# Gate and up jobs of the FFN in halves of 256 columns, in an attention and FFN kernel

## The edit

Each gate and up job covers 256 of the 512 rows of the unit, so there are 12 such jobs instead of 6, and each of TensorE's and VectorE's instructions for them is half as wide. The jobs and VectorE's pieces stand in other steps, and the tanh of the gate stands ahead of group 28 instead of group 16.

```diff
-FFN_JOBS = [(4, "gate", 0), (5, "gate", 1), (6, "gate", 2), (12, "up", 0), (14, "up", 1), (16, "up", 2),
-            (26, "down", 0)]
-DOWN_STEPS = {20: 0, 22: 1, 24: 2, 26: 3}
+FFN_JOBS = [(step, "gate", n) for n, step in enumerate((3, 4, 5, 6, 11, 12))]
+FFN_JOBS += [(step, "up", n) for n, step in enumerate((14, 15, 16, 17, 18, 19))] + [(26, "down", 0)]
+HALF = UNIT // 2
+DOWN_STEPS = {21: 0, 22: 1, 24: 2, 26: 3}
...
-X_T_STEP, K_T_STEP, K_SPLIT_STEP, Q_T_STEP, Q_SPLIT_STEP = 1, 17, 19, 21, 25
+X_T_STEP, K_T_STEP, K_SPLIT_STEP, Q_T_STEP, Q_SPLIT_STEP = 0, 20, 22, 23, 27
...
-TANH_GATE_GROUP = 16
+TANH_GATE_GROUP = 28
...
-                w = w_ffn[:, 0 if name == "gate" else 1, arg * P:(arg + 1) * P]
-                nc.tensor.matmul(misc_ap, w, first_ws.xT, start=True, stop=True).then_inc(main.filled, 1)
+                c, some = arg // 2, slice(arg % 2 * HALF, (arg % 2 + 1) * HALF)
+                w = w_ffn[:, 0 if name == "gate" else 1, c * P:(c + 1) * P]
+                nc.tensor.matmul(misc_ap[:, 0:HALF], w, first_ws.xT[:, some], start=True, stop=True
+                                 ).then_inc(main.filled, 1)
...
-                act.wait_ge(main.free, jobs.filled("gate", HC - 1))
+                act.wait_ge(main.free, jobs.filled("gate", 2 * HC - 1))
...
+                c, some = arg // 2, slice(arg % 2 * HALF, (arg % 2 + 1) * HALF)
                 if name == "gate":
-                    nc.vector.tensor_copy(gate[:, arg, :], misc_ap).then_inc(main.free, 1)
+                    nc.vector.tensor_copy(gate[:, c, some], misc_ap[:, 0:HALF]).then_inc(main.free, 1)
                 elif name == "up":
 
                     dve.wait_ge(gate_tanh_done, u + 1)
-                    nc.vector.scalar_tensor_tensor(tanh_gate[:, arg, :], tanh_gate[:, arg, :], 1.0, gate[:, arg, :],
+                    nc.vector.scalar_tensor_tensor(tanh_gate[:, c, some], tanh_gate[:, c, some], 1.0, gate[:, c, some],
                                                    ALU.add, ALU.mult)
                     dve.drain()
-                    nc.vector.scalar_tensor_tensor(gate[:, arg, :], tanh_gate[:, arg, :], 0.5, misc_ap,
+                    nc.vector.scalar_tensor_tensor(gate[:, c, some], tanh_gate[:, c, some], 0.5, misc_ap[:, 0:HALF],
                                                    ALU.mult, ALU.mult).then_inc(main.free, 1)
```

## The program it belongs to

```python
xn = _layernorm(x, axis=-1)
# attention
qkv = (xn @ Wqkv.T + bqkv).reshape(B, S, 3, H, HD)
q, k, v = (qkv[:, :, 0], qkv[:, :, 1], qkv[:, :, 2])
q = rms_norm(q, qn_w)
k = rms_norm(k, kn_w)
...
scores = jnp.einsum('bhsd,bhtd->bhst', q, k) * scale
attn = jax.nn.softmax(scores, axis=-1)
out = jnp.einsum('bhst,bhtd->bhsd', attn, v)
...
s = out @ Wproj.T + bproj
# FFN
gate = jnp.einsum('bsd,hd->bsh', xn, wg)
up = jnp.einsum('bsd,hd->bsh', xn, wu)
h = jax.nn.silu(gate) * up
g = _silu(jnp.einsum('bsh,dh->bsd', h, wd))
x = x + s * g
```

## The kernel as it stood

| | |
|---|---|
| time, median of 3 | 591.44 us (591.0 to 592.75) |
| the profiled execution | 592.06 us, span 590.3 us |
| TensorE (PE) busy | 506.0 us (86%) |
| ScalarE (ACT) busy | 497.0 us (84%) |
| VectorE (DVE) busy | 312.0 us (53%) |
| GpSimd (POOL) busy | 64.2 us (11%) |
| chain that ended last | PE 45%, ACT 27%, DVE 13%, issue 12% |

### Profiler output for the unedited kernel

The page is one execution under the profiler, slowest core; times in us unless marked ns, Lnnn a source line. Parts: engine busy times, 40 slices in busy tenths (PEclk is TensorE's granted clock), DMA queues, the critical chain, the costliest instruction groups (busy, mean ns, idle before and its releaser), DMA issues.

```text
span 590.3 us, 9738 instructions
## 1 busy us (share of the span) xinstructions
PE 506.0 (86%) x3532; PEld 156.6 (27%) x3532; DVE 312.0 (53%) x840; ACT 497.0 (84%) x531; POOL 64.2 (11%) x161
## 2 busy tenths in 40 slices
PE   0969899989998899989998899989999888888883
PEld 0436222322222222322222222322232211121111
DVE  5886548785682738735593738736594200020002
ACT  0203799998999899998899899998999999999992
POOL 3540011000220011000130011000130000000000
PEclk9998999999999999999999999999999999999997
DMA  7038100420016200320016200230015300010000
GB/s 216 3 137 302 62 1 1 144 72 18 2 72 231 72 2 1 133 83 18 2 70 213 85 9 2 96 118 19 1 58 201 118 19 19 18 37 2 1 0 21
DMA packets 25698, 39.53 MB, mean 67 GB/s; under 512 B 2224, under 2 KB 11312, under 8 KB 25648
## 3 DMA queue, kind: packets, MB, share of 16 engines
q1 hardware_dynamic: 24064, 37.75, 18.8%
q10 hardware_dynamic: 1584, 1.12, 0.6%
HBM read 20.00 MB, written 18.87 MB: 66 GB/s over the span
## 4 chain that ended last, share of the span: by engine, by line
PE 45%; ACT 27%; DVE 13%; issue 12%; DVEq 1%; DMA 1%; ACTq 0%; POOL 0%
ACT probs L783 26%; PE heads_o L690 17%; PE scores L677 11%; PE misc L559 7%; PE misc L567 5%; DVE a_xT L859 4%; PE misc L545 4%; DVE a_xn L831 1%; DVE heads_t L958 1%; DVE post_room L954 1%; PE misc L575 1%; DVE post_room L973 1%; DMA norm_rows<-in_kn_w 1%; DVEq L864 0%; DVE rs_t L838 0%
## 5 line engine op out<-in xcount | busy, mean ns | idle before, releaser
L783 ACT ACTIVATE probs<-scores 128x1024 f32<-128x1024 f32 x512 | 480.0, 1054 | 37.5 <-PE scores L677 36.7
L690 PE MATMUL heads_o<-probs,v_ring 128*32 128x512 f32 x2048 | 272.8, 604 | 37.5 <-ACT probs L783 31.7
L677 PE MATMUL scores<-q_ring,k_ring 32*128 32x512 f32 x1024 | 129.5, 495 | 11.0 <-ACT probs L783 3.7
L677 PEld LDWEIGHTS scores<-q_ring,k_ring 32*128 32x128 f32 x1024 | 49.1, 181 | 229.2 <-ACT probs L783 201.4
L958 DVE STREAM_TRANSPOSE heads_t<-heads_o 128x512 f32<-128x512 f32 x32 | 22.9, 716 | 121.4 <-PE heads_o L690 121.4
L690 PEld LDWEIGHTS heads_o<-probs,v_ring 128*32 128x32 f32 x2048 | 40.7, 107 | 129.9 <-ACT probs L783 87.1
L859 DVE STREAM_TRANSPOSE a_full<-a_sq 32x128 f32<-32x128 f32 x192 | 58.0, 302 | 3.0
L559 PE MATMUL misc<-a_xT,w_ffn 128*128 128x512 f32 x72 | 40.5, 644 | 7.3 <-DVE post_room L973 5.3
L464 POOL TENSOR_TENSOR a_sq<-a_qk 128x1024 f32<-128x1024 f32 x6 | 11.4, 1895 | 248.5 <-DVE v_all L903 248.5
L567 PE MATMUL misc<-w_ffn,gate 128*128 128x128 f32 x192 | 31.4, 308 | 3.8 <-DVE gate L934 3.8
L489 POOL COPY v_ring<-v_all 128x32 f32<-128x32 f32 x128 | 22.5, 227 | 83.6 <-PE heads_o L690 77.6
(11 more groups left out here) (87 smaller groups left out, 254.6 us busy)
## 6 DMA issues: line engine op xcount, KB each, us to landing
q_ring<-q_rows SPq DMA_DIRECT2D x32, 256.0 KB, 4.7
k_ring<-k_rows SPq DMA_DIRECT2D x16, 512.0 KB, 5.5
q_rows<-a_parts SPq DMA_DIRECT2D x14, 512.0 KB, 3.8
k_rows<-a_parts SPq DMA_DIRECT2D x14, 512.0 KB, 3.7
x_all<-in_x SPq DMA_DIRECT2D x8, 256.0 KB, 7.5
out<-joined_x SPq DMA_DIRECT2D x8, 256.0 KB, 2.3
k_rows<-post_room SPq DMA_DIRECT2D x2, 512.0 KB, 3.9
q_rows<-post_room SPq DMA_DIRECT2D x2, 512.0 KB, 8.8
```

The source lines that it names most:

```text
L677: last = nc.tensor.matmul(scores[:, (g + j // 2) % SRING, j % 2, :], k_ring[rows, q, t * P:(t + 1) * P].bitcast(F32R), q_ring[rows, q, :]. ...
L690: last = nc.tensor.matmul(heads_o[j * VW:(j + 1) * VW, :], v_ring[:, q, t, j, :], probs[:, (2 * n + j // 2) % PRING, j % 2, :], start=t == ...
L783: nc.scalar.activation(probs[:, g % PRING, :, :], scores[:, (i * GROUPS + g) % SRING, :, :], ACT.Exp, scale=SCORE_SCALE).then_inc(probs_re ...
```

## A guess before measuring

ScalarE and TensorE were taken as close to each other where the change acts. Jobs (1.2 us) and VectorE's order (3.1 us) lose 4.3 us in six units, 26 us, taken as 22: 591.4 + 22 = 613 us, range 601 to 622.

## Timing with the edit

New time over old: 1.115, so slower.

The kernel after the change takes 660.12 us (657.83 to 661.98), against 592.02 us before on the same chip: a ratio of 1.115, 95% interval 1.1109 to 1.1191. It is 68 us slower.

What follows compares the result with a forecast made beforehand.

Steps and rivals of the forecast that it cites:

- VectorE's order at quad 2: Head matmuls of step 25: TensorE waits 3.5 us because the q transposes precede the heads of step 24; 3.1 us lost per unit.
- ScalarE's filled groups: At the wait for the heads of quad 2: ScalarE's two filled groups hide about 0.4 of TensorE's 3.5 us.
- The first gate job: Steps 4 to 10: TensorE waits one step earlier, four steps of 2.1 us replace three of 2.5: about 0.8 us more.
- The tanh and the up steps: Gate tanh (1.49 us) lands where ScalarE is the limit; alternating up steps give about 0.9 us back.
- net 1.2 us per unit: Jobs of a prepared unit: longer gate stretch and moved tanh, less what the up steps return, lose some 1.2 us.

## Looking back

### Why the prediction had the direction right and the time far too low

Forecast were 613 us, 601 to 622; measured were 660.12 us, 68 us slower instead of 22. In what follows the head matmuls are the eight of a step into `heads_o`, numbered 0 to 31 in a unit.

**The main cause.** The new order gives TensorE, which works through its list in order, up to three waits of 1.8 to 4.4 us in each prepared unit, and the work behind most of them runs at 1.2 instead of 2.4 GHz for a stretch. Three places do this: the head matmuls of quad 3 wait for VectorE to take the heads of quad 2, the scores of the next unit wait for their q load, and the first gate job waits for the transposed x and the joined output. Taken away one after the other, they gave back 22.1 us (heads taken ahead of the q transposes: 638.02 us), 21.2 us (two quads loaded ahead of the q store: 616.81 us) and 15.4 us (gate jobs from step 4 and the tanh one group later: 601.46 us), together 58.7 of the 68 us. The amounts depend on the order, since the first removal made the second wait longer (from 9.7 to 16.8 us in TensorE's waits).

**VectorE's order at quad 2: right, and right in size.** The prediction said that the last up half in step 19 pushes the transposes of k and q past the heads of quad 2 and makes TensorE wait 3.5 us. The trace has 3.61 us in unit 2, and 21.7 us in the six prepared units. It also said that ScalarE's filled groups hide 0.4 us of it and that part is caught up later. Neither showed: the head matmuls 23 and 24 started 3.7 us further apart than before (6.2 instead of 2.5 us), and nothing later in the unit was shorter than before by that amount.

**The clock: the term that was missing behind that wait.** The prediction priced a wait by its length. In the 3.4 us behind the wait the mean granted clock was 0.51 and the eight head matmuls took 1.91 us instead of 1.06; the next two intervals between head matmuls took 5.5 us together instead of 3.9. With 12 extra matmuls in the gap, so that the engine was busy and the wait for the bank stayed, the clock stayed at 1.00, the two intervals were 3.9 us and the kernel took 648.91 us, 11.2 us less. Over the whole run 656.0 us at a mean clock of 0.940 are 656.0 x 0.060 x 2 = 79 us at the lower level; before it was 590.3 x 0.013 x 2 = 15 us, and with the extra matmuls 647.0 x 0.042 x 2 = 54 us. The Trainium skill, "TensorE: Matmul & The Clock Gate", section "HAM oscillation", describes the same pattern: a kernel whose waits for DMA make each next piece start at the lower clock, and prices it at half of the time at that level. By that the estimate for the extra matmuls is (79 - 54) / 2 = 12 us; measured were 9.0 us between the two profiled executions and 11.2 us between the medians. By the same estimate the lower clock costs (79 - 15) / 2 = 32 of the 68 us; TensorE's waits at the three places grew by 21.7 + 9.7 + 6.6 = 38 us.

**The q load at the boundary: no term at all.** The prediction followed VectorE only as far as the heads of quad 2. The q split moved from step 25 to 27, behind the copy of y; SyncE issues the q store behind it and the next unit's loads behind that. TensorE then waited up to 2.9 us for `q_ring`, and in four of the six prepared units head matmuls 30 and 31 started 3.3 to 4.4 us apart instead of 1.8. The kernel before with nothing but VectorE's pieces moved took 606.01 us against 591.43, so this wait and its slow clock cost 14.6 us even without halved jobs.

**The first gate job: seen, but undersized.** The prediction said that TensorE waits one step earlier, for the same event, and that steps 4 to 10 do not shrink; it put this at 0.8 us per unit. The wait grew from at most 1.2 to as much as 3.0 us (in unit 0 from 2.0 to 4.4 us), and head matmuls 0 to 10 took 25.2 us per unit instead of 23.6, slow stretches included. With the other two waits taken out and the gate halves from step 4 they took 22.6 us, less than before. But by then half of the gate's work had left that stretch for steps 11 to 13, and head matmuls 10 to 23 took 27.5 us instead of 25.4: 1.1 us won and 2.1 lost. That the halves in themselves save time is not shown.

**The tanh and the up steps: right in sign, undersized.** Of the net 1.2 us per unit that the prediction put on the jobs, 0.4 us was for these: the tanh lands where ScalarE is the limit, and evened-out up steps give 0.9 us back. Head matmuls 10 to 23 took 27.3 us per unit instead of 25.4, 1.9 us more, so the 0.9 us do not show. With the first two waits taken out, a tanh of only 256 of its 1536 columns (0.42 instead of 1.48 us, the rest left out) brought 616.81 down to 613.58 us, half of what was cut. Head matmuls 10 to 23 still took 26.8 us then, 1.4 more than before, so most of that loss is not the tanh's length.

**What stays open.** With the three waits cut, 9.7 us over the kernel before remain. Units 1 to 5 are on the mean 1.0 us longer (68.0 against 67.0). Unit 0 is 5.1 us longer (73.4 against 68.3), of which about 3 us is a wait at its end that this variant has and the changed kernel has not (4.9 us from head matmuls 31 to the next unit's first, 2.2 us there). Twice as many jobs cost TensorE an estimated 12 x 0.63 - 6 x 1.05 = 1.3 us per unit, from the times of a half and a whole job in the chains of waits; how the remainder divides between this and the new places of the jobs and the tanh was not measured apart.

### What to carry to other kernels

When a job list is moved, follow each in-order engine to every piece that another engine or a transfer waits for, not to the first collision only: here the same late chain hit the heads of quad 2 and then, through a split, a store and a load in one queue, the next unit's start. Price a wait of TensorE of a few microseconds by its length plus the work behind it at half clock: behind the wait for the heads 1.6 us came on top of 3.7 us. And when jobs are smoothed over steps, keep the first of them behind the data that it needs, and count the steps that take the moved work as well as those that lose it: here the smoothed jobs gained nothing even with the waits cut (601.46 us against 591.80).

### What the runs showed of the hardware

- Waits of 3.6 us (for the heads), of 2.9 and of 1.8 us (for the q load) in the kernel after, and of 2.7 us (for the gate job in unit 2, with the heads and the loads put first), were each followed by a stretch at 1.2 GHz; behind the one of 1.8 us the head matmuls took 1.94 us twice instead of 1.06. In the kernel before, whose waits at these three places were at most 1.2 us (2.0 in unit 0), the granted clock is 1.00 in every stretch from 108 to 580 us.
- Not every such wait had it: with the heads and the loads put first, the wait of the gate job is 2.67 us in unit 2 and in unit 4; the head matmuls behind it took 1.93 us in unit 2 and 1.07 us in unit 4. So the length of a wait alone did not settle it.
- Half a job costs more than half. For TensorE a gate or up job took 0.63 us at 256 columns in the chain of waits, where 512 took 1.05; for VectorE the copy out of the bank took 424 ns instead of 690.
- A 3.6 us wait for another engine can be listed as "issue": the wait for `heads_t` was so listed six times, and only the timeline, and the run with matmuls in the gap, tie it to VectorE.
